# Expert stage in pairs of tiles, row normalisation on ScalarE, filler rows issued from two queues

## The edit

- Steps go by pairs of tiles. Most instructions of ScalarE and DVE in the expert stage take 512 (or 256) columns in place of 256 (or 128). `gt` stays at eight tiles, now four pairs.
- The normalisation goes from DVE to ScalarE, one instruction per tile.
- The first bias goes from ScalarE's activation into a matmul of two rows (`b1s`). The second relu's remainder is read from PSUM by DVE, with no second ScalarE relu.
- The pipeline: in step p ScalarE normalises pair p+1 and puts out pair p-2; DVE finishes pair p-2.
- The filler blocks of experts 8 to 23 are issued by ScalarE, those of 0 to 7 and 24 to 31 by SyncE.

```diff
-            for t in range(-lead, TILES + 4):
-                if experts and 0 <= t < TILES and t % PACK == 0:
-                    words[t // PACK] = load_row(eng, 0, t // PACK, 1, E ** PACK - 1)[0]
-                fstep(tiles(t))
+            for p in range(-lead, PAIRS + 3):
+                fstep(pairs(p))
...
             def tile(n, lap, r):
 
-                wait(sp, s_["f_out"], lap * NG + (n + 1 - NG))
+                wait(sp, s_["f_out"], lap * (NG // 2) + (n // 2 + 1 - NG // 2))
                 sp.dma_start(gt[:, n, :], rows[bass.ds(r, P), :]).then_inc(t_in[n], 16)
...
             tiles_of(0)
-            for k in range(1, E // PADS_AT):
-                pad_rows(k)
+            pad_rows(sp, 3)
...
+            act.wait_ge(s_["p_rows"], 1)
+            act.wait_ge(pad_out, 16)
+            pad_rows(act, 1)
+            pad_rows(act, 2)
+
+            def normed(p):
+                j, i, m, lap = p
+                for u in range(2):
+                    act.wait_ge(t_in[2 * m + u], lap * 16 + 16)
+                wait(act, s_["f_t"], j + (-1))
+                for u in range(2):
+                    last = a_.activation(gn[:, i, u, :], gt[:, 2 * m + u, 0:D], ACT.Identity,
+                                         bias=gt[:, 2 * m + u, D + 1:D + 2], scale=gt[:, 2 * m + u, D:D + 1])
+                last.then_inc(s_["f_norm"], 1)
...
+                for d, stage in ((1, normed), (0, moved_hi), (-1, hidden_hi), (-2, relu_out)):
+                    p = at_(d)
+                    if p is not None:
+                        stage(p)
...
+            def moved_lo(p):
+                j, i, m, lap = p
                 dve.wait_ge(s_["f_hi"], j + 1)
-                v_.tensor_tensor(gx[:, n % 2, 1, :, :], S[n % 2][:, 0:D].rearrange("p (k t) -> p k t", k=KT),
-                                 gx[:, n % 2, 0, :, :], ALU.subtract).then_inc(s_["f_lo"], 1)
...
+                v_.tensor_tensor(gx[:, i, 1, :, :, :], S[i][:].rearrange("p (u k t) -> p u k t", u=2, k=KT),
+                                 gx[:, i, 0, :, :, :], ALU.subtract).then_inc(s_["f_lo"], 1)
+
+            def hidden_lo(p):
+                j, i, m, lap = p
+                dve.wait_ge(s_["f_hs"], j + 1)
+                v_.scalar_tensor_tensor(out=hs[H:P, i, :, :], in0=ST[i][H:P, 0:2 * P].rearrange("p (u t) -> p u t", u=2),
+                                        scalar=0.0, in1=hs[H:P, i, :, :], op0=ALU.max, op1=ALU.subtract
+                                        ).then_inc(s_["f_hlo"], 1)
+
+            def finish(p):
+                j, i, m, lap = p
                 dve.wait_ge(s_["f_yr"], j + 1)
-                wait(dve, t_out[n], lap * 16)
-                v_.scalar_tensor_tensor(out=yo[n], in0=yr[:, n % 2, :], scalar=tg[:, 1:2], in1=gt[:, n, 0:D],
+                for u in range(2):
+                    wait(dve, t_out[2 * m + u], lap * 16)
+                v_.scalar_tensor_tensor(out=yo[m], in0=yr[:, i, :, :], scalar=tg[:, 1:2], in1=gt[:, 2 * m:2 * m + 2, 0:D],
                                         op0=ALU.mult, op1=ALU.add)
-                v_.tensor_copy(ido[:, n:n + 1], gt[:, n, D + 2:D + 3].bitcast(U32)).then_inc(s_["f_out"], 1)
+                v_.tensor_copy(ido[:, 2 * m:2 * m + 2], gt[:, 2 * m:2 * m + 2, D + 2].bitcast(U32)).then_inc(s_["f_out"], 1)
 
             def fstep(at_):
-                for d, stage in ((1, normed), (0, moved_lo), (-2, hidden_lo), (-4, finish)):
-                    t = at_(d)
-                    if t is not None:
-                        stage(t)
...
+                for d, stage in ((0, moved_lo), (-1, hidden_lo), (-2, finish)):
+                    p = at_(d)
+                    if p is not None:
+                        stage(p)
...
+            def hidden(p):
+                j, i, m, lap = p
                 pe.wait_ge(s_["f_lo"], j + 1)
-                wait(pe, s_["f_hr"], j + (-1))
...
+                wait(pe, s_["f_hlo"], j + (-1))
+                for u in range(2):
+                    e = held[2 * j + u]
+                    bank = ST[i][:, u * P:(u + 1) * P]
+                    t_.matmul(bank, b1s[:, bass.ds(e, P)], ones16[:], start=True, stop=False)
...
+                p0, p1, p2 = at_(0), at_(-1), at_(-2)
```

More of the change, by code:

```diff
@@ L59 @@
 NG = 8
-BODY = 24
+PAIRS = TILES // 2
 NOBODY = 1 << 20
@@ L139, in build @@
         tg = sb("tg", [P, 2])
-        b1c = sb("b1c", [P, E])
-        b2hl = sb("b2hl", [E, 2, D], F16)
+        b2hl = sb("b2hl", [E, 2, 2, D], F16)
         w1s = sb("w1s", [P, 2, E * KT * P], F16)
@@ L187, in build @@
         bo_b = ot_flat[:, 2 * P:2 * P + D]
-        b2raw = ot_flat[0:E, 4 * P:4 * P + D]
-        rw_raw = ot_flat[:, 6 * P:6 * P + KT * E].rearrange("p (k e) -> p k e", k=KT)
+        b2raw = ot_flat[0:E, 4 * P:4 * P + 2 * D].rearrange("p (a n) -> p a n", a=2)
+        rw_raw = ot_flat[:, 8 * P:8 * P + KT * E].rearrange("p (k e) -> p k e", k=KT)
         lg = sb("lg", [P, GB, E])
@@ L226, in build @@
         gt = x2[:].rearrange("p a b n -> p (a b) n")
-        yr = xn2[:, 0:2, :]
+        yr = xn2[:].rearrange("p (a u) n -> p a u n", a=2)
         ido = posn[:].rearrange("p b e -> p (b e)")[:, 0:NG].bitcast(U32)
-        yo = [buf[:, b, :] for buf in (xin, xn) for b in range(GB)]
-        gn = yin_flat[:, 0:2 * D].rearrange("p (g n) -> p g n", g=2)
-        hr = yin_flat[:, 2 * D:2 * D + 2 * P].rearrange("p (g n) -> p g n", g=2)
+        yo = [buf[:, 2 * u:2 * u + 2, :] for buf in (xin, xn) for u in range(2)]
+        gn = yin_flat.rearrange("p (a u n) -> p a u n", a=2, u=2)
         b2s = qstk[0:2, 0:2, :, :].rearrange("p a b n -> p (a b n)")
-        gx = qs[:].rearrange("p a k t -> p (a k t)")[:, 0:4 * KT * P].rearrange("p (g a k t) -> p g a k t", g=2, a=2, k=KT)
-        hs = ks[:].rearrange("p a k t -> p (a k t)")[:, 0:2 * P].rearrange("p (g t) -> p g t", g=2)
+        b1s = kstk[0:2, 0:2, :, :].rearrange("p a b n -> p (a b n)")
+        gx = qs[:].rearrange("p a k t -> p (a k t)").rearrange("p (g a u k t) -> p g a u k t", g=2, a=2, u=2, k=KT)
+        hs = ks[:].rearrange("p a k t -> p (a k t)")[:, 0:4 * P].rearrange("p (g u t) -> p g u t", g=2, u=2)
         S = [pb("S0"), pb("S1")]
@@ L241, in build @@
         names = """consts w_in w_in2 w_raw8 w_hi w_lo g_in tanh_done bias_in bv_wide bvwo_ready
-        gb_a gb_done row_in pool_set av_set b2_hi b2_lo b2_rows
+        gb_a gb_done row_in pool_set av_set b2_w b2_hi b2_lo b2_rows
         ln1_st ln1_mv ln1_sm xn_done y_hi y_t xt_ready xt_hi xt_lo q_ready q_hi q_lo k_ready k_hi k_lo
@@ L249, in build @@
         t_link p_rows t_cols t_tr t_rows
-        f_norm f_t f_hi f_lo f_h f_hs f_hr f_hlo f_y f_yr f_out f_carry""".split()
+        f_norm f_t f_hi f_lo f_h f_hs f_hlo f_y f_yr f_out f_carry""".split()
         s_ = {n: sem(n) for n in names}
@@ L279, in schedule, with pad_rows @@
                 step(Group(n))
+        def pad_rows(eng, k):
+            for e in range(PADS_AT * k, PADS_AT * k + PADS_AT, PADS_AT // 2):
+                ends = nc.values_load_multi_w_load_instructions(prow[0:1, e:e + PADS_AT // 2], engines=[eng.engine],
+                                                                min_val=0, max_val=PADS)[1]
+                for r in ends:
+                    eng.dma_start(rows[bass.ds(r, P), :], pad[:, :]).then_inc(pads_done[k], 16)
         def load_row(eng, row, first, n, top):
@@ L284, in load_row, with tiles_schedule, pairs @@
                                                             min_val=0, max_val=top)[1]
-        def tiles_schedule(eng, fstep, lead, experts=(), scale=1):
-            words, held = {}, {}
-            def tiles(t):
+        def tiles_schedule(fstep, lead):
+            def pairs(p):
                 def get(d):
[L295 to L300, removed]
-                return get
-            for t in range(-lead, TILES + 4):
-                if experts and 0 <= t < TILES and t % PACK == 0:
-                    words[t // PACK] = load_row(eng, 0, t // PACK, 1, E ** PACK - 1)[0]
-                fstep(tiles(t))
+                    j = p + d
+                    return (j, j % 2, j % (NG // 2), j // (NG // 2)) if 0 <= j < PAIRS else None
+                return get
+            for p in range(-lead, PAIRS + 3):
+                fstep(pairs(p))
         @block.sync
@@ L331, in _ @@
             sp.dma_start(bo_b[:, :], bo.partition_broadcast(P)).then_inc(s_["bias_in"], 16)
-            sp.dma_start(b1c[:, :], b1).then_inc(s_["bias_in"], 16)
-            sp.dma_start(b2raw[:, :], b2).then_inc(s_["bias_in"], 16)
+            sp.dma_start(b2raw[:, 1, :], b1).then_inc(s_["bias_in"], 16)
+            sp.dma_start(b2raw[:, 0, :], b2).then_inc(s_["bias_in"], 16)
             sp.dma_start(rw_raw[:, :, :], rw.rearrange("(t p) n -> p t n", p=P)).then_inc(s_["bias_in"], 16)
@@ L410, in _ @@
             for n in range(2):
[L411 to L419, removed]
+                sp.dma_start(b2s[n:n + 1, :], b2hl[:, n, 0, :]).then_inc(s_["b2_rows"], 16)
```

(123 more changed lines are left out.)

## The program it belongs to

```python
x = x + tanh(g_xattn) * cross_attention(layernorm(x), ctx)   # 16 heads of 16
h = layernorm(x).reshape(-1, 256)                            # 8192 tokens
routed = argmax(h @ router_w.T + router_b, -1)               # one of 32 experts
def expert_mlp(w1, b1, w2, b2):                              # 256 -> 64 -> 256
    return relu(relu(h @ w1 + b1) @ w2 + b2)
x = x + tanh(g_ffn) * vmap(expert_mlp)(...)[routed, arange(8192)]
```

## Where the time went without the edit

| | |
|---|---|
| time, median of 3 runs | 786.79 us |
| profiled execution, its own time | 789.92 us |
| its span | 788.1 us |
| busy over the span: TensorE, DVE, ScalarE, GpSimd | 79%, 73%, 59%, 58% |
| first tile loads issued | 582.74 us |
| load of the ninth tile issued | 611.41 us |
| 24 filler blocks issued by SyncE between them | in 20.12 us |
| expert stage, per tile on DVE (mean ns of L1002, L1008, L1014, L1021, L1023) | 425, 416, 290, 485, 146 |
| ScalarE, mean ns: a relu of 256 columns (L759), a copy of 512 columns (L721) | 384, 588 |
| GpSimd, one scatter of a tile (L590) | 1.01 us |
| mean granted TensorE clock | 0.911 of full |

### Profiler output for the unedited kernel

One profiled execution on the slowest core, in us unless ns is written; L12 is line 12 of the kernel. 1 busy time (PEld: TensorE's weight loads), 2 busy tenths in 40 slices (PEclk: granted clock), 3 DMA queues, 4 the chain that ended last, 5 costly groups with the idle time before them and its releaser, 6 DMA issues.

```text
span 788.1 us, 22770 instructions
## 1 busy us (share of the span) xinstructions
PE 624.8 (79%) x7430; PEld 383.9 (49%) x7430; DVE 574.3 (73%) x1575; ACT 468.5 (59%) x996; POOL 460.2 (58%) x690
## 2 busy tenths in 40 slices
PE   1556889999999999999999998788223798888881
PEld 0322455655665665665655655555212455454550
DVE  2323778888888888898898887774542688888882
ACT  4232467667667667667667666555012588878882
POOL 3455446567767767768768754255411466656664
PEclk9976899999999999999999997999555589989996
DMA  4299577657758758758758735101045344444430
GB/s 128 89 187 193 137 199 193 150 154 192 157 175 192 167 161 197 152 180 194 161 165 199 158 113 112 56 30 57 27 142 170 113 131 132 142 134 133 140 99 0
DMA packets 77866, 110.55 MB, mean 140 GB/s; under 512 B 11558, under 2 KB 64443, under 8 KB 74688
## 3 DMA queue, kind: packets, MB, share of 16 engines
q1 hardware_dynamic: 70080, 92.23, 47.1%
q0 software_dynamic: 7680, 16.93, 6.3%
HBM read 70.68 MB, written 42.27 MB: 143 GB/s over the span
## 4 chain that ended last, share of the span: by engine, by line
PE 41%; issue 19%; DVE 16%; POOL 12%; ACT 6%; DMA 3%; SPq 1%; POOLq 1%; ACTq 0%; DVEq 0%
PE M L1177 11%; POOL out L590 8%; PE S L1078 7%; PE AV L1100 7%; PE M L1266 6%; DVE mx L815 5%; DVE xt L844 4%; DVE ot L922 3%; PE ST L1177 3%; POOL carry_p L463 2%; PE S L1205 2%; DMA w2r<-w 2%; ACT pt L643 2%; DVE st L886 2%; PE S L1249 1%
## 5 line engine op out<-in xcount | busy, mean ns | idle before, releaser
L815 DVE TENSOR_REDUCE mx<-S 128x4 f32<-128x512 f32 x256 | 170.8, 684 | 26.2 <-PE S L1078 24.4
L643 ACT ACTIVATE pt<-ST 128x512 f32<-128x512 f32 x256 | 150.3, 603 | 32.9 <-PE ST L1084 31.9
L1078 PE MATMUL S<-kstk,qstk 48*128 48x128 f16 x1024 | 102.8, 223 | 17.7 <-DVE mx L815 15.4
L1100 PE MATMUL AV<-pt,v 128*18 128x128 f32 x2048 | 104.5, 282 | 5.6 <-ACT pt L643 5.6
L1084 PE MATMUL ST<-qstk,kstk 49*128 49x128 f16 x1024 | 102.1, 221 | 0.5 <-ACT pt L643 0.5
L1078 PEld LDWEIGHTS S<-kstk,qstk 48*128 48x128 f16 x1024 | 58.7, 96 | 82.4 <-issue 47.5
L463 POOL TENSOR_TENSOR carry_p<-zero_e 128x1 f32<-128x1 f32 x97 | 23.2, 239 | 114.8 <-DVE posi L837 56.4
L1177 PE MATMUL ST<-qs,w1s 128*128 128x128 f16 x576 | 68.7, 243 | 9.1 <-issue 4.6
L569 POOL DMA_INDIRECT expert_rows<-x,posi x64 | 63.3, 989 | 17.2 <-issue 17.2
L744 ACT CAST qs<-S 128x256 f16<-128x256 f32 x96 | 35.7, 372 | 61.9 <-PE S L1290 60.5
L1290 PE MATMUL S<-ident,yin 128*128 128x128 f32 x192 | 42.8, 310 | 33.4 <-DVE yin L1002 24.9
(11 more groups left out here) (182 smaller groups left out, 1505.1 us busy)
## 6 DMA issues: line engine op xcount, KB each, us to landing
x<-expert_rows SPq DMA_DIRECT2D x96, 130.0 KB, 2.1
xin<-x SPq DMA_DIRECT2D x16, 512.0 KB, 7.8
yin<-ctx_t SPq DMA_DIRECT2D x16, 512.0 KB, 7.5
q_image<-qs SPq DMA_DIRECT2D x64, 128.0 KB
k_image<-ks SPq DMA_DIRECT2D x64, 128.0 KB
qstk<-q_image SPq DMA_DIRECT2D x32, 256.0 KB, 5.3
kstk<-k_image SPq DMA_DIRECT2D x32, 256.0 KB, 7.7
xres<-x SPq DMA_DIRECT2D x16, 512.0 KB, 6.6
```

What stands on the lines that cost most here:

```text
L643: a_.activation(pt[:, c % NPT, :], ST[c % 2][:], ACT.Exp, scale=0.25 / (WS * WS)).then_inc(s_["exp_done"], 1)
L815: v_.reduce_max(mx[:, b, CH * cc:CH * cc + CH], S[(c + 1) % 2][:].rearrange("p (h t) -> p h t", h=CH), X).then_inc(s_["s_max"], 1)
L1078: last = t_.matmul(S[(c + 1) % 2][:, cols], qstk[row:row + STACK, n1.tri, hp, tok], kstk[row:row + STACK, n1.tri, hp, tok], start=True, st ...
L1100: last = t_.matmul(AV[b % 2][32 * i:32 * i + VW, cc * P:(cc + 1) * P], v[:, g.tri, h:h + VW], pt[:, c % NPT, i * P:(i + 1) * P], start=Tru ...
```

## Expected

The row load, in series with every step, bounds the kernel at 6.1 us per pair: pair 1 finished near 604, 43 steps to 866, three ungated to 875, scatters and tail 3 + 8.5, about 886, some 1 less outside the profile; 885, range 850 to 912.

## Measured

The changed kernel takes 921.87 us (median of 10 runs, 919.12 to 924.38) beside 787.7 us for the kernel before: ratio 1.17, 95% interval 1.1673 to 1.1728. It is slower by 134 us. The forecast was slower, 885 us, with a range that ended at 912. Of the four runs with sixteen buffers further down, two lie over 1.5% above the fastest and count as slow, so what that kernel gains is given as a range.

The account below looks back on a forecast made before the run.

Parts of the forecast that it names:

- the load of the next rows: Expert stage: normalise(p+1) needs the load that waits for finish(p-3), so the load stands in series with every step.
- That busy time falls and does not count: Last stage: DVE about 1.9 us per pair, 1 us per tile, against 1.76; busy time alone promises a gain.
- That TensorE works inside the wait for the load: Expert stage: TensorE's work falls within the load's wait; no term for it in the 6.1 us per pair.
- The time, 885 us with a top of 912: Whole kernel: 885 us, range 850 to 912; slower by over 1% given 0.92.
- the sum of one ring: Loop per pair, id copy's end through load, normalisations and finish: 6.1 us, 3.05 per tile against 1.74.
- The ScalarE and DVE part: Loop per pair: two normalisations 0.8, then high part, hidden, output and DVE's low parts and finish, 2.5 in all.
- The load part: Loop per pair: id copy's end to issue 0.16, issue to first use 2.22, second tile issued 0.45 later.
- The start: Start of the expert stage: DVE's 15.4 us stall shrinks to some 3, pair 1 finishes near 604.
- The end: After the 43 steps, at 866: three ungated steps to 875, then last scatters and the tail, 3 + 8.5.
- the 886 us of the sum: Whole kernel in the profile: 43 steps of 6.1 give 866, ungated ones 875, scatters and tail about 886.
- The filler rows: Start: 24 filler blocks on SyncE took 20.1 us; 16 go to ScalarE, so DVE's 15.4 us stall shrinks to some 3.
- The normalisation on ScalarE: Rival in the run with normalisation back on DVE: ScalarE's load is the main cause, 790 to 820 us; no chance given.

## Review

### Why the time went up, and by more than forecast

**The main cause, seen rightly: the load of the next rows came to stand in series with every step.** The change keeps eight row buffers but uses them as four pairs, and a pair needs its buffer for four whole steps, from the normalisation of step p to the finish of step p+3. The next load waits for the finish, and ScalarE, which goes in program order, puts the normalisation of that load ahead of everything else in the step. With eight buffers a pair takes 6.47 us in a plain step, one whose loads land in some 2.1 us each, and 2.87 of it are the load; before, two tiles took 3.5 us. The number that shows it: with sixteen buffers and nothing else changed the kernel took 795.8 to 812.4 us (median 808.2) in place of 921.9, so 110 to 126 of the 134 us are back. From the other side, the old kernel with its loads held back to six buffers rose from 791 to 995 us, with no other part of the change in it.

The Trainium skill, "DMA: Bandwidth & Descriptors", in its anatomy of a DMA on GpSimd's path, gives a fixed cost of about 2.0 us per DMA, mostly the receipt of the last write. The trace has a time of that size on SyncE's queue: 2.1 us from issue to landing for a 130 KB tile, median, before and after; what the receipt has of it, no run here shows. A pipeline hides such a time or pays it; here it was hidden before and is paid once per pair after.

**That busy time falls and does not count: right.** The pairs did cut DVE's work to 2.0 us per pair (0.69, 0.43, 0.75, 0.16), from 1.76 per tile, and ScalarE needs 2.6. Both sat idle for most of the stage.

**That TensorE works inside the wait for the load: right, but it hides a second cost.** With 8 of the 12 first-layer matmuls of each pair left out, and eight buffers, the kernel took 923.4 us, no less than 921.9. Yet its clock was 0.50 in the whole stage (1.2 GHz), against 1.00 (2.4 GHz) in most of it before, and it was 0.50 in most of the stage with sixteen buffers, too. That is why these alone do not get back to the old time: TensorE is then busy without a break, 4.47 us per pair at 0.50 and 3.56 at a mean of 0.73, and the kernel stays 9 us (by its two quickest runs) to 17 us (by the median of four) above the old one on the same chip. With sixteen buffers and the same matmuls left out it took 787.5 us, 1.7 above the old one. So the loss has two layers: the load in series, and under it TensorE's work at half clock, of which leaving out a third took 7 to 15 us off once the load was hidden. What the full clock would give back was not measured, as no run with pairs had it throughout.

**The time, 885 us with a top of 912: wrong, by 37 us.** The step that failed is the sum of one ring, 6.1 us per pair, taken 43 times.

- The ScalarE and DVE part was put at 3.3 us and measured 3.60. The two normalisations were priced at 0.8 us from a relu of 256 columns (384 ns) without operands per row. With a scale and a shift per row, the instruction takes 592 ns, and the two hold ScalarE for 1.00. The trace before had the price of such an operand, as the lines below show. The finish took 752 ns, not 690. The load part was right: 2.83 forecast, 2.87 measured. A plain step is thus 6.49 us on the mean of 35, which over 43 steps makes 17 us, 13 of them from the ScalarE and DVE part.
- Eight of the 43 steps took 7.1 to 8.4 us, as the load came later than in the others. They add 9 us. The forecast had no term for loads that land late; the landing of a tile took 2.0 to 4.0 us. In each of the eight a 16 KB transfer of the queue that the profile calls "instruction" began between the issue and the landing; in the 35 other steps this happened once, 0.1 us before the landing. No run took these transfers away, so that they delay the loads is likely but not shown.
- The start was 4.5 us later than forecast: pair 1 was finished at 608.5 us, not at 604. The first loads went out at 585.98 in place of 582.74, as the filler blocks of two queues ran together and took 3.3 and 4.0 us to land, each queue's median, against 2.4 before. The first four tiles then took 3.2 to 3.6 us to land, against a median of 2.1.
- The end, behind the last step that waits for a load, took 22.1 us, not 20.5.

4.5 + 17 + 9 + 1.6 = 32 us, which takes the 886 us of the sum to the span of 918. The other 4 us: the forecast put the time 1 us below the span, and the median lies 3.0 above it.

ScalarE in the kernel before: 256 columns from SBUF with a constant scale, 512 columns from PSUM with one bias per row, and 512 columns from PSUM without.

```profile
L607 ACT ACTIVATE xn<-xn 128x256 f32<-128x256 f32 x4 | 1.3, 398 | 0.0
L681 ACT ACTIVATE qs<-M,bqk 128x512 f16<-128x512 f32 x32 | 22.0, 688 | 45.5 <-PE M L1177 44.4
L721 ACT CAST xt<-S 128x512 f16<-128x512 f32 x32 | 17.2, 589 | 53.9 <-PE S L1249 53.9
```

One operand per row costs 99 ns there (a relu of 512 columns from PSUM without one takes 591 ns in the changed kernel, too), and the normalisation with two of them takes 194 ns more than the 398. The source makes little of it: 398 ns from SBUF, 384 from PSUM.

A late load of the changed kernel, from the view of its transfers from 660 to 667 us (packets, MB, share; issues, KB, median us to landing):

```profile
q8 instruction: 1, 0.02, 0.8%
x<-expert_rows SPq DMA_DIRECT2D x2, 130.0 KB, 3.4
```

**The filler rows: right.** Two queues for them were forecast to shrink the 15.4 us stall at the ninth tile to some 3. Alone on the old kernel they made it 9 us faster (777.0 against 785.8 us), with the ninth tile's load at 599.61 us in place of 611.41. In the changed kernel that load went out at 602.22 us, 0.2 us after the first pair was finished, and the stall was 3.7 us; what the two queues are worth there, no run measured. The Trainium skill, "Perfetto Trace Analysis", section "DMA Optimizations", says that balancing the DMAs over the engines that can issue them may help where the making of descriptors is the limit. SyncE's 24 blocks in 20.1 us, with the DMA engines 49% busy from 590 to 610 us, and the 9 us agree with that; what SyncE spent the 0.84 us per block on isn't shown.

**The normalisation on ScalarE: a part of the ring, not the cause.** Put back on DVE it gave 887.4 us, a step of 5.66 us: ScalarE's place in the ring costs 34 to 38 us, and the load was still in it.

### What to carry to other kernels

When steps are made larger, count how many steps a buffer is held from the load to its last reader, and compare that with the number of buffers in steps, not in tiles: the difference is the slack that hides the load, and at zero the load's whole time is added to each step. The engine shares say nothing of it; the sum along the ring (free, issue, landing, first reader, ..., last reader) gives the period to a few per cent if each term is taken from a row of the same form and with the same kinds of operands: here the ring was forecast at 6.1 us and took 6.49, and half of the gap is the two instructions that were priced without theirs. And take parts of a change one by one: here the filler rows, a gain of 9 us alone, came with a loss of 134.

### What the runs showed of the hardware

- ScalarE's 128x256 instruction from SBUF to SBUF with a scale and a bias per row took 592 ns, with a constant scale 398 ns, and its 128x256 relu from PSUM 384 ns. With 512 columns from PSUM, one bias per row took 688 ns against 589 without. So it is the operands per row, some 100 ns each, and not the source.
- TensorE, busy for 30.0 of 30 us in each window from 610 to 670 us with sixteen buffers, stayed at a granted clock of 0.50, while the kernel before, less busy (26 of 30 us), ran at 1.00. With the pairs and eight buffers it was 0.50 for the whole stage, and so it was from 640 to 760 us in the old kernel with its loads held back to six buffers, where TensorE was busy for 34 of each 60 us. Why these streams of matmuls aren't given the full clock stays open. A busy share near 100% in the records is thus no sign of full clock.
- Eight of 43 pairs of loads landed in 2.8 to 4.0 us (the slower of the two) in place of some 2.1, each with a 16 KB "instruction" transfer begun between issue and landing. The trace puts five of those waits of ScalarE down to no releaser that it knows, though each ended 0.07 or 0.08 us after the landing. Without slack every such delay is paid in full: 9 us here.
